# ScalarE copies the transposed P ahead of the exponentials of the same slot

**Trace summary.** One profiled execution on the slowest core, in us unless ns is written; L12 is line 12 of the kernel. 1 busy time (PEld: TensorE's weight loads), 2 busy tenths in 40 slices (PEclk: granted clock), 3 DMA queues, 4 the chain that ended last, 5 costly groups with the idle time before them and its releaser, 6 DMA issues.

```text
span 1069.4 us, 19003 instructions
## 1 busy us (share of the span) xinstructions
PE 1029.2 (96%) x5796; PEld 819.5 (77%) x5796; DVE 742.7 (69%) x2069; ACT 576.5 (54%) x1616; POOL 656.8 (61%) x586
## 2 busy tenths in 40 slices
PE   8889999999999779999999999999999999999998
PEld 7557777677777558888888888887888888888887
DVE  6668788788787867656677756678756668555544
ACT  3688878788888743443364344354434444443341
POOL 2374665565668666767477755657765759666630
PEclk9989999999999989999999999999999999999999
DMA  9012222222323225122126221207222114412102
GB/s 341 24 32 79 73 88 77 82 89 69 120 88 90 70 79 177 40 81 61 57 79 217 59 75 46 76 25 238 79 79 60 40 51 141 125 54 66 40 20 79
DMA packets 77970, 92.69 MB, mean 87 GB/s; under 512 B 5296, under 2 KB 42672, under 8 KB 77872
## 3 DMA queue, kind: packets, MB, share of 16 engines
q1 hardware_dynamic: 77440, 91.51, 27.0%
q10 hardware_dynamic: 432, 0.01, 0.0%
HBM read 74.72 MB, written 16.78 MB: 86 GB/s over the span
## 4 chain that ended last, share of the span: by engine, by line
PE 83%; ACT 8%; DVE 5%; issue 2%; DMA 1%; POOL 1%; SPq 0%; DVEq 0%; ACTq 0%
PE bank L570 24%; PE bank L572 24%; PE bank L571 23%; ACT sc L845 5%; PE bank L628 3%; PE bank L637 3%; PE bank L617 3%; PE bank L596 2%; ACT pT L838 2%; DVE sc L1184 1%; DMA wq_raw<-in_wqT 1%; PE bank L645 1%; DVE oT_hi L1113 1%; ACT qT L853 0%; DVE op_lo L1101 0%
## 5 line engine op out<-in xcount | busy, mean ns | idle before, releaser
L1243 DVE TENSOR_TENSOR res<-bank,res 128x512 f32<-128x512 f32 x256 | 175.6, 688 | 158.3 <-PE bank L572 155.2
L845 ACT ACTIVATE sc<-sc,neg_max 128x128 f32<-128x128 f32 x512 | 198.5, 392 | 63.0 <-DVE neg_max L1184 63.0
L1384 POOL TENSOR_TENSOR sc<-sc,row_inv 128x512 f32<-128x512 f32 x128 | 139.7, 1098 | 132.7 <-DVE row_inv L1173 132.7
L929 ACT ACTIVATE part<-bank,b_col 128x512 f32<-128x512 f32 x128 | 88.1, 688 | 209.6 <-PE bank L572 209.4
L570 PE MATMUL bank<-w_hi,h_lo 128*128 128x512 f32 x512 | 199.6, 390 | 1.4 <-DVE res L1243 1.3
L572 PE MATMUL bank<-w_hi,h_hi 128*128 128x512 f32 x512 | 199.4, 389 | 0.0
L571 PE MATMUL bank<-w_lo,h_hi 128*128 128x512 f32 x512 | 199.2, 389 | 0.0
L570 PE MATMUL bank<-op_hi,a_lo 128*128 128x512 f32 x448 | 177.6, 396 | 2.4 <-DVE op_lo L1101 2.2
L572 PE MATMUL bank<-op_hi,a_hi 128*128 128x512 f32 x448 | 175.3, 391 | 0.0
L571 PE MATMUL bank<-op_lo,a_hi 128*128 128x512 f32 x448 | 175.1, 391 | 0.0
L1413 POOL TENSOR_TENSOR a_lo<-a_raw,a_hi 128x512 fp32r<-128x512 f32 x64 | 73.7, 1156 | 139.9 <-ACT a_hi L882 139.9
(11 more groups left out here) (80 smaller groups left out, 1865.7 us busy)
## 6 DMA issues: line engine op xcount, KB each, us to landing
a_raw<-in_w SPq DMA_DIRECT2D x64, 256.0 KB, 3.2
w_raw<-in_w SPq DMA_DIRECT2D x32, 512.0 KB, 3.6
xn<-in_x SPq DMA_DIRECT2D x32, 256.0 KB, 2.7
res<-in_x SPq DMA_DIRECT2D x32, 256.0 KB, 2.7
x_between<-res SPq DMA_DIRECT2D x32, 256.0 KB, 2.1
xn<-x_between SPq DMA_DIRECT2D x32, 256.0 KB, 3.4
res<-x_between SPq DMA_DIRECT2D x32, 256.0 KB, 4.0
out<-res SPq DMA_DIRECT2D x32, 256.0 KB, 2.5
```

Of the source, the lines that this page charges most:

```text
L845: last = act.activation(sc[:, n, t, :], sc[:, n, t, :], ACT.Exp, bias=neg_max[:, n, t:t + 1], scale=-1.0, accum_out=row_sum[:, n, t:t + 1])
L929: act.activation(part[k][:], UP_BANK[X][:, :], ACT.Relu if k == 3 else ACT.Identity, bias=b1_col[:, m:m + 1]).then_inc(lifted, 1)
L1243: dve.tensor_tensor(res_of(t), ACC_BANK[t % 4][:, :], res_of(t), ALU.add).then_inc(added, 1)
L1384: pool.tensor_tensor(sc[:, n], sc[:, n], row_inv[:, n, :].unsqueeze(2).to_broadcast([P, 4, KEYS]), ALU.mult).then_inc(scaled, 1)
```

**Old kernel.**

| | before |
|---|---|
| median of 3 runs | 1069.86 us |
| the profiled execution, its own time | 1071.23 us |
| its span in the profile | 1069.4 us |
| PE busy | 1029.2 us (96%) |
| VectorE (DVE) busy | 742.7 us (69%) |
| GpSimd (POOL) busy | 656.8 us (61%) |
| ScalarE (ACT) busy | 576.5 us (54%) |
| chain that ended last | PE 83%, ACT 8%, DVE 5%, issue 2% |
| four exponentials' line, ACTIVATE sc L845 | x512, 392 ns each |

**Reference program.**

```python
def xattn(q, k, v, mask, Wq, bq, Wk, bk, Wv, bv, Wo, bo):
    qh, kh, vh = heads(q, Wq, bq), heads(k, Wk, bk), heads(v, Wv, bv)   # y = x @ W.T + bias
    scores = jnp.einsum('bhqd,bhkd->bhqk', qh, kh) / math.sqrt(32)
    scores = jnp.where(mask == 0, -1e9, scores)
    weights = softmax(scores)
    out = jnp.einsum('bhqk,bhkd->bhqd', weights, vh)
    return out @ Wo.T + bo

x = x + xattn(layernorm(x), ctx, ctx, mask, ...)
x = x + relu(layernorm(x) @ W1 + b1) @ W2 + b2
```

**Change tried.** In the list of ScalarE the call that copies the transposed P (`pT_out`, of the unit three slots back) moves from behind `exps` to in front of it, in every slot. Both functions stay as they are, and so do the lists of the other engines.

```diff
@@ ScalarE, attention(blk), for u in range(UNITS)
                     if blk.last and u == OPERAND_HI_LAST:
                         operand_hi_out(0, 0)
                         operand_hi_out(0, 1)
+                    if not (blk.first and u < LAG):
+                        pT_out(blk, u)
                     exps(blk, u)
                     if blk.before_last() and u in PANEL_0_ACT:
                         panel_hi(0, 0, PANEL_0_ACT[u])
-                    if not (blk.first and u < LAG):
-                        pT_out(blk, u)
                     for kind, which, job, n in blk.jobs(u):
                         if kind == "q":
                             q_copy(job, JOB_BANK[n], which, blk.at(UNITS, TILES * (which - 1)))
```

**Effect.** Faster: a run takes 1.2% less time than it did.

The kernel with the change takes 1057.43 us (median of 4 runs, 1054.90 to 1057.98), against 1069.73 us for the kernel before (4 runs, 1067.77 to 1072.79). The ratio is 0.9882, 95% interval 0.9869 to 0.9895: 12.3 us faster. The forecast was 1061 us, within a range of 1055 to 1068.

What follows compares the result with a forecast made beforehand. The prediction took PE to bound attention: 11.7 us of its waits for the copy, less 1.6 for the copy of q and 1 at start and end, is about 9 us, so 1069.9 - 9 = 1061 us, range 1055 to 1068.

Steps and rivals of the forecast that it cites:

- PE is the bound, and its waits for the copy are the gain: In attention, matmuls follow with few gaps; those ScalarE causes are PE's waits for a ring bank, 11.7 us in all.
- The copy was to start about 1.6 us earlier: On ScalarE, the copy of transposed P no longer stands behind four exponentials of about 0.39 us each.
- 11.7 us of waits should nearly all go: PE's waits for the copy pT: 6.4 us before transposes of x, 5.3 us before transposes of P.
- a loss of about 1 us at the start and the end: At the start and end of attention, 1 us lost once.
- Late exponentials cost little: Within a group, exponentials may be 1 to 1.6 us late; their result is used three slots on, ScalarE has idle time.
- 0.2 us in each of eight: Near each block's end, the copy of q moves back about a microsecond; 0.2 us reaches the scores, 1.6 us over 8 blocks.
- The loop without slack: ScalarE and PE wait on each other: 0.6 us in each of 32 groups, 19 us, 1077 us; chance slower by over 0.5%: 0.07.
- 11.7 less 1.6 and 1: Attention: 11.7 us of PE waits, less 1.6 for the later copy of q and 1 at start and end: about 9 us.
- The wait of 1.22 us: PE idle before the transpose needing slot 1's bank, at 206.20; the copy starting 1.6 us earlier was to cover it.

**Why the prediction was right, and where its sum was off.**

**The cause.** Before the change, PE stood still twice in the first group of a block because a ring bank (one of the two PSUM banks that take its transposes in turn) was still full: ScalarE did four exponentials before it copied the transposed P out, and PE needed that bank sooner. With the copy in front, the first groups of seven blocks took 72.07 us instead of 81.34, which is 9.27 of the 13.1 us that attention gained in the profiled runs. This is shown from two sides. With the new order in slots 0, 1 and 2 alone, the first group of a steady block fell from 11.49 to 10.05 us (10.03 with the whole change), and the kernel took 1059.77 us, 9.6 us under the 1069.37 us of before measured beside it. With the old order kept and the exponentials of slots 1 and 2 done as two of 256 columns in place of four of 128 (which leaves out a part of the softmax), the copies had 0.56 us less in front of them in each slot; the same group fell by 1.12 us to 10.37, and the kernel took 1062.41 us beside 1067.86. With the new order everywhere but in slots 0 to 2, it took 11.35 or 11.45 us and the kernel took 1067.59 us.

**"PE is the bound, and its waits for the copy are the gain": right.** PE is 83% of the chain that ended last before and 80% after, and the waits of its matmuls for the copy are gone after 60 us. The copy was to start about 1.6 us earlier; in slots 1 and 2 of a steady block it started 1.5 us earlier. The Trainium skill, in "Perfetto Trace Analysis", section "Optimization Strategy", says that a gap that keeps returning on the engine which ought to be saturated can mean that SBUF or PSUM space is missing for the next tile. This trace agrees: gaps of about 0.45 and 0.56 us came back in each steady block at the same two places, both for a PSUM bank. But the buffers need not grow; emptying them 1.5 us earlier was enough.

**"11.7 us of waits should nearly all go": the size was off in three ways, two up and one down.**

First, the waits were read from 60 us on, but attention begins before that. The timeline of the kernel before, 36 to 60 us, has these (idle time before the matmul in brackets):

```profile
42.64 0.95 PE L596 MATMUL bank<-ident,xn 128*128 128x128 f32 x4 [2.43 <-ACT pT L838]
...
54.11 0.66 PE L596 MATMUL bank<-ident,xn 128*128 128x128 f32 x4 [2.38 <-ACT pT L838]
56.12 0.79 PE L628 MATMUL bank<-ident,sc 128*128 128x128 f32 x4 [1.36 <-ACT pT L838]
...
58.14 1.12 PE L628 MATMUL bank<-ident,sc 128*128 128x128 f32 x4 [0.38 <-ACT pT L838]
```

They are 6.6 us in four waits, and the first two are the longest of all. One more wait for the same copy, before the product with V, lies in the window that was read but was left out of the sum:

```profile
PE bank L637 <- ACT pT L838: 1.5, 1, 1.5
```

With the change, 2.8 us of waits for the copy are left from 36 to 60 us (1.15, 0.23 and 1.46), and 2.6 us of waits for VectorE are new there. With the change in all blocks but the first, the kernel took 1059.32 us instead of 1057.43, and the first block 2.78 us longer by the trace. The prediction had put down a loss of about 1 us at the start and the end, for which it read no row; one such loss did come, a wait of 1.05 us for the copy of q at 67.79 us, but in sum there was a gain of 2.45 us in the first block and nothing at the end.

Second, an idle time of PE in the trace is shorter than what the wait costs. In a steady block the two waits of the first group read 0.45 and 0.56 us, 1.01 in all, and removing them took 1.46 us off the group. Over blocks 1 to 7 the printed waits of the first groups are 6.94 us, and these groups lost 9.27. The recorded duration of a matmul is 0.39 us where the next one starts 0.23 us later, so the record of the last one before a wait can cover some of the stall. From start to start the two places show 1.04 against 0.44 us, and 0.96 against 0.23: 1.33 of the 1.46 us. The Trainium skill, "Perfetto Trace Analysis", section "Tensor Engine Instruction (MATMUL, LD_WEIGHTS)", says that the profiler's window for TensorE opens at the prefetch and closes at an estimated end. The measured 0.39 us beside a step of 0.23 us fits that.

Third, and against the gain, the wait in the third group of a block did not go away but changed its owner. Before, PE waited 0.40 us in slot 9 for the copy of P out of a bank; now it waits at the next use of the same bank, in slot 10, for VectorE, which has not yet emptied the transpose of x from slot 9. Timelines of block 4, kernel before and then kernel after:

```profile
225.12 0.65 PE L596 MATMUL bank<-ident,xn 128*128 128x128 f32 x4 [0.40 <-ACT pT L838]
```

```profile
219.54 0.65 PE L596 MATMUL bank<-ident,xn 128*128 128x128 f32 x4 [0.52 <-DVE xT_lo L1078]
```

The third group took 10.39 to 10.51 us in blocks 1 to 5 (10.51 to 10.53 before). In block 6 it fell from 11.35 to 10.40, and in the last block, where no wait for VectorE took its place, from 10.53 to 9.77.

**"Late exponentials cost little": right.** The second group is unchanged (10.01 against 10.03 us). The fourth, in which the copy of q stands behind the late exponentials, went from 10.30 to between 10.37 and 10.46 us: 0.07 to 0.16 us in a block, 0.66 us in six blocks, where 0.2 us in each of eight had been put down. The timelines show the copy of q and the scores that need it, kernel before and then kernel after:

```profile
281.81 0.68 ACT L853 ACTIVATE qT<-bank,bq_col 128x512 f32<-128x512 f32 x1
...
283.57 1.17 PE L617 MATMUL bank<-kT,qT 32*128 32x128 f32 x32
```

```profile
273.45 0.67 ACT L853 ACTIVATE qT<-bank,bq_col 128x512 f32<-128x512 f32 x1
...
274.27 1.18 PE L617 MATMUL bank<-kT,qT 32*128 32x128 f32 x32
```

The copy ended 1.08 us before the scores; now it ends 0.15 us before them, and from the product with V to the scores it takes 1.13 us instead of 1.00. With the new order in slots 0 to 2 alone the fourth group stayed at 10.30. The loop without slack, which would have brought 1077 us, did not appear: it needed a loss of 0.6 us in each group.

**The sum.** Forecast: 11.7 less 1.6 and 1, about 9 us. By the trace: 9.27 us in the first groups of seven blocks, 2.45 us in the first block, 1.38 us net in the other groups (0.95 in the third of block 6, whose wait for the copy was 0.85 us, and 0.76 in the third of the last block, less the 0.66 of the fourth groups). That is 13.1 us in the profiled runs, beside 12.3 us between the medians. So the mechanism was right, but the forecast came as near as it did because its misses went both ways. The wait of 1.22 us from which the size was read is also the least typical one: it stands in the first group of block 4, where steady blocks have 0.45, and this group gained only 0.37 us.

**What stays open.** The first group of block 4 is 11.90 us long with the change, 12.27 before and 10.56 with only slots 0 to 2 changed. Block 4 opens the second pass of the kernel's loop over pairs of blocks. VectorE there begins its work 2.8 to 3.1 us after its last reciprocal of the block before; why it takes that long was not found. That reciprocal waits for exponentials, and it comes 1.5 us later where the late exponentials reach the end of a block (0.59 instead of 2.10 us before the first scores). VectorE then begins 2.56 us after the first scores with the change, but 0.92 us before and 1.22 us with only slots 0 to 2 changed, and with the change PE waits 1.34 us for the scaled P. So late exponentials make this place dearer, by the traces; no run moved those of the block's end alone. How much of the first block's 2.45 us is idle time, how much is the clock (below) and how much is scatter was not separated either: with the new order in slots 3 to 15 alone, which is the whole change for this block, it gained 1.30 us.

**What to carry to other kernels.**

Where an engine both empties PSUM banks that PE waits for and does longer work whose result is needed much later, try the emptying first in its list. Look for the few places where it matters: of the 10.65 us that the seven later blocks gained, 9.39 came from 3 slots of 16. Before trusting a sum of PE's waits, take it from the very start of the stage, and measure each stall from start to start against an undisturbed step rather than by the idle time printed. Then ask which wait stands directly behind the one removed: of the waits for the copy, most of those in the third group only passed to VectorE.

**What the runs showed of the hardware.**

The change also took a stretch of half clock away in the first block. Busy time by window, kernel before (window, its length, PE busy, weight loads, DVE, ACT, POOL, then the granted clock, DMA share and GB/s):

```profile
41.00:42.00 1.00, 0.00 (x0) 0.00 (x0) 1.00 (x12) 1.00 (x6) 0.56 (x1) 1.00 0.00 0
...
43.00:44.00 1.00, 1.00 (x5) 0.90 (x4) 0.52 (x2) 1.00 (x6) 0.98 (x1) 0.50 0.00 0
```

The kernel after at the same time, and ten microseconds later:

```profile
43.00:44.00 1.00, 1.00 (x8) 0.86 (x7) 0.97 (x3) 1.00 (x7) 0.61 (x1) 1.00 0.42 160
...
53.00:54.00 1.00, 0.58 (x3) 0.59 (x4) 1.00 (x8) 1.00 (x5) 1.00 (x1) 0.50 0.00 0
```

Before, PE did nothing in the microsecond from 41 us on, in its wait of 2.43 us, and from 43 to 46 us the granted clock was 0.50, which is 1.2 GHz instead of 2.4. After, that wait is 1.15 us and the clock stays at 1.00 there; the second group of all takes 8.57 us instead of 11.45. All kernels of the study agree on this: the five with the order of before in this block have half clock between 41 and 48 us and a second group of 11.18 to 11.45 us; the two with the new order in it have the clock at 1.00 there, and the group took 8.57 and 8.58 us.

What follows is less regular. In the kernel after, the next group gives back 0.79 us (11.89 against 11.10), with the clock at 0.50 from 53 to 59 us. Up to 100 us the kernel before has half clock in three stretches of about 3.4 us each (from 43, 56 and 70 us on), and the kernel after has a single one of 6.8 us. But the other kernel with the new order in the first block has 13.7 us of it, and the one that keeps the old order in that block alone has 3.4 and 6.8 us. So the early stretch went with the gap, but the runs do not show that the time at half clock shrinks in sum. The Trainium skill, "TensorE: Matmul & The Clock Gate", section "The HAM clock gate (the "warmup" mystery)", calls the clock two-valued and driven by how busy the engine has lately been; apart from the microseconds in which it changes, every one from 36 to 66 us in these traces reads 1.00 or 0.50.
